# Row maxima copied and applied by constant selector matmuls, VectorE's long steps in a fixed phase, 4-bit weights read as fp8 without a cast

## The edit

The maxima are copied as they come out of the transpose (`mts`, 64x128), and the spreading moves to TensorE: for each of four rows i a constant selector `sel[:, i, :]` (weights, 32x128, -1 in row i) multiplies `mts`, 8 matmuls of 128 columns for the 2 of 512. The split bytes are read by the FFN matmuls directly as fp8, so that a nibble v counts as v/512; the factor XS = 512 is put into the normalised tokens and taken out of keys' and queries' product, values and the rank-16 path. `split`, the reciprocal and the two halves of the output product of `attn_out`, and GpSimd's `add_og` are placed at fixed phases of the period.

```diff
+XS = 512.0
+AT_LONG = 8
+def phased(s, phase, period=HP):
+    return s + (S0 + phase - s) % period
...
 def low_slot(u):
     ready = unit_end(u) + 6
+    if u % MT == MT - 2:
+        return phased(ready, 0) if ready < S0 + HP * (NH - 1) else unit_end(u) + 18
...
 def dequant_slot(n):
     nb, c = divmod(n, 8)
-    return 512 * (nb - 1) + (60, 160, 260, 360, 462, 474, 486, 500)[c]
+    b = 512 * (nb - 1)
+    if c < 4:
+        return phased(b + 60 + 100 * c, AT_LONG)
+    return phased(b + 457, AT_LONG) + HP * (c - 4)
 
 def og_slot(m):
-    return S0 + HP * (16 * m + 17) + 45
+    return S0 + HP * (16 * m + 20) + AT_LONG
 
 def direct(u):
-    return low_slot(u) + 7 > og_slot(u % MT) + 40
+    return low_slot(u) + 7 > og_slot(u % MT) + 2 * HP + 35
...
-    _a = max(og_slot(_u % MT) + 8, _s + 16)
+    _a = max(og_slot(_u % MT) + 2 * HP, _s + 16)
     if _add:
         _a = max(_a, _add[-1] + 4)
+    _a = phased(_a, HP + 7, 2 * HP)
...
-        ffw = sb("ffw", [128, 3, 4, 2048], FP8, TB)
-        ffw8 = sb("ffw8", [128, 3, 4, 2048], U8, TB)
+        ffw = sb("ffw", [128, 3, 4, 2048], U8, TB)
...
                 if m == 0 and q == 0:
-                    e.wait_ge(s_fq, 8 * nb + c + 1)
+                    e.wait_ge(s_dq, 8 * nb + c + 1)
...
-                               ffw[:, hb % 3, c % 4, q * 512:(q + 1) * 512],
+                               ffw[:, hb % 3, c % 4, q * 512:(q + 1) * 512].bitcast(FP8),
...
-                for j in (2 * hh, 2 * hh + 1):
-                    ins = e.matmul(ps[:, j * 512:(j + 1) * 512], ones[32 * j:32 * j + 32, :],
-                                   rmx[32 * j:32 * j + 32].rearrange("p i e -> p (i e)"),
-                                   start=False, stop=True, skip_group_check=True)
+                if H == 0:
+                    e.wait_ge(s_sel, 16)
+                for i in range(4):
+                    for j in (2 * hh, 2 * hh + 1):
+                        ins = e.matmul(ps[:, j * 512 + i * 128:j * 512 + (i + 1) * 128],
+                                       sel[32 * j:32 * j + 32, i, :], mts[32 * j:32 * j + 32, :],
+                                       start=False, stop=True, skip_group_check=True)
...
-                e.tensor_tensor(rmx[p0:p0 + 64], mt.unsqueeze(1).broadcast_to([64, 4, 128]),
-                                mask[p0:p0 + 64, 4:8].unsqueeze(2).broadcast_to([64, 4, 128]),
-                                ALU.mult).then_inc(s_r, 1)
+                e.tensor_copy(mts[p0:p0 + 64, :], mt).then_inc(s_r, 1)
...
-            def attn_out(m):
+            def attn_recip(m):
                 e.wait_ge(s_od, 16 * (m + 1))
                 e.reciprocal(ods[:, 8, :], ods[:, 8, :]).then_inc(s_og, 1)
-                e.wait_ge(s_og, 2 * m + 1)
+
+            def attn_out(m, half):
+                e.wait_ge(s_og, 3 * m + 1)
...
+                d = slice(64 * half, 64 * half + 64)
+                e.tensor_tensor(og.rearrange("p (d h) -> p d h", h=8)[:, d, :],
+                                ods[:, 0:8, d].rearrange("p h d -> p d h"),
+                                ods[:, 8, d].unsqueeze(2).broadcast_to([128, 64, 8]),
                                 ALU.mult).then_inc(s_og, 1)
...
-                    attn_out(m)
+                    attn_recip(m)
+                for half in range(2):
+                    m = hit(s, og_slot(0) + HP * (half + 1), 16 * HP, MT)
+                    if m is not None:
+                        attn_out(m, half)
...
-            for n in range(8):
-                cast(n)
...
-                if s - 7 in DEQ_AT:
-                    cast(DEQ_AT[s - 7])
```

More of the change, by code:

```diff
@@ L136, in build_program @@
     identin = nc.dram_tensor("identin", [128, 128], BF16, kind="ExternalInput").ap()
-    maskin = nc.dram_tensor("maskin", [128, 8], BF16, kind="ExternalInput").ap()
+    maskin = nc.dram_tensor("maskin", [128, 4], BF16, kind="ExternalInput").ap()
+    selin = nc.dram_tensor("selin", [128, 512], BF16, kind="ExternalInput").ap()
     lscin = nc.dram_tensor("lscin", [17, 1], F32, kind="ExternalInput").ap()
@@ L175, in build_program @@
         mx = sb("mx", [128, 2, 128], BF16, TB + 35328)
-        rmx = sb("rmx", [128, 4, 128], BF16, TB + 35840)
+        sel = sb("sel", [128, 4, 128], BF16, TB + 35840)
         et = sb("et", [128, 2048], BF16, TB + 36864)
@@ L190, in build_program @@
         ident = sb("ident", [128, 128], BF16, TB + 80384)
-        ones = sb("ones", [128, 128], BF16, TB + 80640)
-        mask = sb("mask", [128, 8], BF16, TB + 80896)
+        mts = sb("mts", [128, 128], BF16, TB + 80640)
+        mask = sb("mask", [128, 4], BF16, TB + 80896)
         bvs = sb("bvs", [128, 8], F32, TB + 80928)
@@ L243, in build_program @@
         s_dq = sem("dq")
-        s_fq = sem("fq")
         s_fr = sem("fr")
@@ L254, in build_program @@
         s_y = [sem("y0"), sem("y1"), sem("y2")]
+        s_sel = sem("sel")
         s_kl = [sem("kl0"), sem("kl1")]
@@ L347, in sp_prog @@
                 kq_store(n)
-            e.wait_ge(s_bias, 3)
+            e.wait_ge(s_bias, 4)
             wq_load(0)
@@ L407, in sp_prog @@
             kq_load(0)
+            e.dma_start(out=sel.rearrange("p i e -> p (i e)"), in_=selin).then_inc(s_sel, 16)
             v_load(0)
@@ L430, in sp_prog @@
                     if m >= 1:
-                        e.wait_ge(s_og, 2 * m)
+                        e.wait_ge(s_og, 3 * m)
                     e.dma_start(out=ods.rearrange("p h d -> p (h d)"),
                                 in_=od[m * 128:(m + 1) * 128, :]).then_inc(s_od, 16)
-                m = hit(s, og_slot(0) + 12, 16 * HP, MT)
+                m = hit(s, og_slot(0) + 2 * HP + 6, 16 * HP, MT)
                 if m is not None:
-                    e.wait_ge(s_og, 2 * (m + 1))
+                    e.wait_ge(s_og, 3 * (m + 1))
                     e.dma_start(out=ogd[m * 128:(m + 1) * 128, :], in_=og).then_inc(s_ogs, 16)
@@ L656, in values @@
                         e.wait_ge(s_zero, 2)
-                        e.wait_ge(s_ones, 2)
+                        e.wait_ge(s_ones, 1)
                     else:
@@ L747, in split @@
                 src = raw[:, n % 2, :].bitcast(U8)[:, 0:4096:4]
-                e.tensor_scalar(ffw8[:, hb % 3, c % 4, 0:1024], src, 4, None,
+                e.tensor_scalar(ffw[:, hb % 3, c % 4, 0:1024], src, 4, None,
                                 ALU.logical_shift_right)
-                e.tensor_scalar(ffw8[:, hb % 3, c % 4, 1024:2048], src, 15, None,
+                e.tensor_scalar(ffw[:, hb % 3, c % 4, 1024:2048], src, 15, None,
                                 ALU.bitwise_and).then_inc(s_dq, 1)
@@ L763, in dve_prog @@
             e.wait_ge(s_bk, 16)
-            e.tensor_copy(bias[:, 0:2, :].rearrange("p a n -> p (a n)"),
-                          bkraw).then_inc(s_bias, 1)
+            e.tensor_scalar(bias[:, 0:2, :].rearrange("p a n -> p (a n)"), bkraw, XS, None,
+                            ALU.mult).then_inc(s_bias, 1)
             for m in range(MT + 2):
@@ L776, in dve_prog @@
             e.wait_ge(s_bias, 2)
-            e.tensor_tensor(bias[:, 2:4, :].rearrange("p a n -> p (a n)"), bqraw[:, 0:1024],
-                            bqraw[:, 1024:2048], ALU.add).then_inc(s_bias, 1)
+            e.tensor_tensor(bqraw[:, 0:1024], bqraw[:, 0:1024], bqraw[:, 1024:2048],
+                            ALU.add).then_inc(s_bias, 1)
+            e.wait_ge(s_bias, 3)
+            e.tensor_scalar(bias[:, 2:4, :].rearrange("p a n -> p (a n)"), bqraw[:, 0:1024],
+                            XS, None, ALU.mult).then_inc(s_bias, 1)
             i = 0
@@ L843, in add_low @@
                                 ALU.add).then_inc(s_t2, 1)
-            def attn_out(m):
+            def attn_recip(m):
                 e.wait_ge(s_od, 16 * (m + 1))
                 e.reciprocal(ods[:, 8, :], ods[:, 8, :]).then_inc(s_og, 1)
-                e.wait_ge(s_og, 2 * m + 1)
-                if m >= 1:
+            def attn_out(m, half):
+                e.wait_ge(s_og, 3 * m + 1)
+                if m >= 1 and half == 0:
                     e.wait_ge(s_ogs, 16 * m)
@@ L853, in attn_out @@
                         e.wait_ge(s_fx, n_fix)
-                e.tensor_tensor(og.rearrange("p (d h) -> p d h", h=8),
-                                ods[:, 0:8, :].rearrange("p h d -> p d h"),
-                                ods[:, 8, :].unsqueeze(2).broadcast_to([128, 128, 8]),
+                d = slice(64 * half, 64 * half + 64)
+                e.tensor_tensor(og.rearrange("p (d h) -> p d h", h=8)[:, d, :],
+                                ods[:, 0:8, d].rearrange("p h d -> p d h"),
+                                ods[:, 8, d].unsqueeze(2).broadcast_to([128, 64, 8]),
                                 ALU.mult).then_inc(s_og, 1)
@@ L885, in act_prog @@
                     e.wait_ge(s_eps, 1)
-                e.activation(std, mv[:, 1:2], AF.Sqrt, bias=epsc).then_inc(s_sq, 1)
+                e.activation(std, mv[:, 1:2], AF.Sqrt, bias=epsc,
```

(18 more changed lines are left out.)

## The computation

```python
xn = _layernorm(x, axis=-1)
# attention among the 32 heads of ONE token (D = 128 positions, 32 heads, 8 kv heads repeated 4 times)
q = einsum('bse,edh->bsdh', xn, Wq) + bq;  k, v likewise, then repeated
scores = einsum('bsdh,bseh->bsde', q, k) / sqrt(128)      # 128 x 128 for each token
attn = softmax(scores, axis=-1)
a = einsum('bsde,bseh->bsdh', attn, v).reshape(x.shape)
# FFN: one 4096 x 4096 linear with 4-bit weights, per-output scale and zero, and a rank-16 addition
W = nibbles(qweight) * scales[:, None] + zeros[:, None]
f = xn @ W.T + (xn @ lora_A.T) @ lora_B.T * 2.0
out = x + a + f
```

## The kernel as it stood

| what | before |
|---|---|
| time, median of 3 runs | 2182.52 us (2180.08 to 2423.36) |
| profiled execution, its own time | 2170.67 us |
| its span (slowest core; the cores: 2140.1 to 2169.1) | 2169.1 us |
| TensorE matmul busy | 1940.7 us, 89% |
| VectorE busy | 1070.3 us, 49% |
| ScalarE busy | 570.7 us, 26% |
| GpSimd busy | 606.1 us, 28% |
| granted TensorE clock, by core | 0.962 to 0.969 |
| chain that ended last, by engine | PE 67%, DMA 18%, DVE 6%, issue 4% |

### Profiler output for the unedited kernel

How to read it: one execution, slowest core, us unless ns; L and a number is a source line. 1 busy time by engine, 2 the same in 40 slices (tenths; PEclk the granted TensorE clock), 3 DMA queues, 4 the chain that set the end, 5 groups by cost and what they waited for, 6 DMA issues and landing times.

```text
span 2169.1 us, 34863 instructions; the slowest of 8 cores (2140.1 to 2169.1 us)
## 1 busy us (share of the span) xinstructions
PE 1940.7 (89%) x11776; PEld 814.5 (38%) x11776; DVE 1070.3 (49%) x1337; ACT 570.7 (26%) x562; POOL 606.1 (28%) x560
## 2 busy tenths in 40 slices
PE   0889797997999999999999999998999999889998
PEld 0444243433444444433333333333333333333343
DVE  2765242432004211466666666765666666756521
ACT  1655000000100001233333333432433433423300
POOL 0000000000000000243343444453455455555443
PEclk9999898988999999999999999999999999999999
DMA  8566958888017711234444444443544544554442
GB/s 202 194 219 188 231 197 205 267 256 267 20 59 230 241 39 49 79 107 119 117 121 127 127 127 136 131 133 116 165 131 127 171 137 131 162 163 135 140 140 68
DMA packets 183293, 324.07 MB, mean 149 GB/s; under 512 B 76626, under 2 KB 104530, under 8 KB 169682
## 3 DMA queue, kind: packets, MB, share of 16 engines
q1 hardware_dynamic: 138624, 282.71, 41.0%
q0 software_dynamic: 4112, 25.45, 6.0%
q10 hardware_dynamic: 40386, 13.69, 2.7%
HBM read 254.41 MB, written 84.41 MB: 156 GB/s over the span
## 4 chain that ended last, share of the span: by engine, by line
PE 67%; DMA 18%; DVE 6%; issue 4%; ACT 2%; POOL 2%; SPq 1%; DVEq 0%; POOLq 0%; ACTq 0%
PE pd L595 34%; PE ps L529 11%; PE ps L551 9%; DMA out<-fy 3%; PE ps L621 3%; DMA wraw<-wq 3%; PE pa L663 2%; DMA vd<-stg 2%; DMA xt<-xin 2%; DMA lsc<-lscin 2%; PE ps L643 1%; ACT xns L893 1%; DMA kd<-stg 1%; PE ps L509 1%; DVE stats L693 1%
## 5 line engine op out<-in xcount | busy, mean ns | idle before, releaser
L595 PE MATMUL pd<-ffw,xnT 128*128 128x512 fp8e4 x4096 | 982.8, 388 | 2.6 <-DVE tt L842 2.4
L595 PEld LDWEIGHTS pd<-ffw,xnT 128*128 128x128 bf16 x4096 | 372.6, 99 | 501.4 <-issue 151.1
L815 DVE TENSOR_REDUCE mx<-ps 128x8 bf16<-128x1024 f32 x256 | 313.0, 1223 | 284.9 <-PE ps L621 284.6
L931 ACT ACTIVATE et<-ps 128x1024 bf16<-128x1024 f32 x256 | 261.5, 1021 | 663.9 <-PE ps L643 663.9
L529 PE MATMUL ps<-ring,xnT 128*128 128x512 bf16 x1536 | 338.0, 383 | 22.8 <-DVE stg L716 18.3
L551 PE MATMUL ps<-xnT,ring 128*128 128x512 bf16 x1024 | 232.7, 391 | 39.3 <-ACT stg L908 23.8
L1010 POOL TENSOR_TENSOR qbd<-qst,mask 128x512 bf16<-128x512 bf16 x128 | 133.1, 1040 | 384.7 <-PE ps L643 384.7
L529 PEld LDWEIGHTS ps<-ring,xnT 128*128 128x128 bf16 x1536 | 151.1, 99 | 209.3 <-issue 32.3
L825 DVE TENSOR_TENSOR rmx<-ps,mask 64x512 bf16<-64x512 bf16 x256 | 175.6, 686 | 97.1 <-PE ps L630 95.2
L1018 POOL TENSOR_TENSOR xr<-xr,tt 128x512 f32<-128x512 f32 x128 | 170.4, 1333 | 135.4 <-DVE tt L842 135.4
L716 DVE TENSOR_TENSOR stg<-ps,bias 128x512 bf16<-128x512 f32 x64 | 43.8, 690 | 319.4 <-PE ps L529 230.7
(11 more groups left out here) (57 smaller groups left out, 1174.9 us busy)
## 6 DMA issues: line engine op xcount, KB each, us to landing
wraw<-wq SPq DMA_DIRECT2D x64, 1024.0 KB, 7.2
xt<-xin SPq DMA_DIRECT2D x16, 2048.0 KB, 9.7
raw<-qt SPq DMA_DIRECT2D x64, 512.0 KB, 4.5
xr<-xin SPq DMA_DIRECT2D x128, 256.0 KB, 3.3
out<-xr SPq DMA_DIRECT2D x128, 256.0 KB, 2.2
fy<-out SPq DMA_DIRECT2D x62, 256.0 KB, 4.1
out<-fy SPq DMA_DIRECT2D x62, 256.0 KB, 3.6
od<-avs ACTq DMA_DIRECT2D x512, 18.0 KB
```

What stands on the lines that cost most here:

```text
L595: ins = e.matmul(pd[u % 3][:, :], xnT[:, k, m * 128:(m + 1) * 128], ffw[:, hb % 3, c % 4, q * 512:(q + 1) * 512], start=(c == 0 and q == 0 ...
L815: e.reduce_max(dst, ps[:, hh * 1024:(hh + 1) * 1024].rearrange("p (j i e) -> p j i e", j=2, i=4), axis=AX.X).then_inc(s_mx, 1)
L931: e.activation(et[:, hh * 1024:(hh + 1) * 1024], ps[:, hh * 1024:(hh + 1) * 1024], AF.Exp, scale=INVSQ).then_inc(s_ex, 1)
```

## On the chip

Run time went down by 5.1%.

| what | before | after |
|---|---|---|
| time, median | 2181.3 us | 2068.43 us (2064.76 to 2073.06) |
| ratio to before, 95% interval | | 0.9487 (0.9459 to 0.9514) |
| profiled execution, its own time | 2170.67 us | 2070.4 us |
| its span | 2169.1 us | 2068.8 us |

Some runs fall into a slower state with a lower granted clock on one die (2423.36 us), and a ratio compares the other runs alone, with runs of the kernel before made at the same time, so that it differs a little from a quotient of medians.

What follows compares the result with a forecast made beforehand. From about 890 us on it took the kernel to be bound by TensorE, busy nine tenths of the time. 2182.5 less 62 us of waits plus 8 us for selector matmuls gave about 2128 us, 8 times in 10 between 2092 and 2172.

Steps and rivals of the forecast that it cites:

- 62 of those 79.7 us of waits: TensorE's waits for spread maxima (47.0 us), block-diagonal keys (21.5) and row maxima (11.2): 62 us expected to go.
- its case for a slower kernel: Eight matmuls in single file cost 59 us, half of 62 us goes as late row maxima stall transposes: 2210 us; slower 0.08.
- 8 us for eight selector matmuls: On TensorE, every period: row groups overlap, eight take about what two take; 0.03 us more allowed, times 256.
- the shorter copy and the new places: VectorE's 686 ns spread becomes a 0.2 us copy; dequantisation and halved 2.06 us output product move behind it; GpSimd's additions behind keys.
- the dropped casts: Casts leave ScalarE, for which TensorE hardly waits: worth nothing by itself.

## Review

### Why the prediction was wrong

The prediction was 2128 us, faster by 2.4%; the kernel took 2068.43 us, faster by 5.1%. Direction and mechanism (long steps that stand ahead of what TensorE waits for) were right, the size was not.

- The main cause of the measured outcome: the long steps of VectorE and GpSimd mostly no longer hold up what TensorE needs next, so most of its waits of several microseconds are gone, and with them the low clock behind most of these. In the stage that FFN and attention share, 103.9 us shorter on the slowest core, TensorE's waits for maxima and keys fell from 79.7 to 19.0 us, and the clock lost there from 37.5 to 6.8 us (time multiplied by what the granted clock lacks to 1.00, added up); small waits fell by 3 us, and 9 us are left.
- The prediction reckoned that 62 of those 79.7 us of waits would go. 60.7 went. It gave no working for the 62, so that the hit is partly luck: the wait for the spread maxima, 47.0 us, went whole, that for GpSimd's keys fell from 21.5 to 2.7 us, and that for the row maxima rose from 11.2 to 16.3 us, as its case for a slower kernel had warned.
- The step that failed: it priced a stall at its own length and nothing behind it, and so left a term of 31 us (37.5 less 6.8) out of the sum. The page before showed a granted clock of 0.96 to 0.97, and the prediction did not ask why. After a stall of 2.65 us that ended at 1267.66 us TensorE ran at half its clock, 0.50, for some 6 us. The proof is a run with added work: ten useless matmuls were put into each of the 15 stalls that the output product makes. Before, the half clock followed 92 of these 120 stalls (15 on each of eight cores); filled, 9 of 120. One such period fell from 9.97 to 7.05 us, and the kernel before became faster, 0.9967 (0.9945 to 0.9989), although VectorE was as late as ever. The Trainium skill has the mechanism: "TensorE: Matmul & The Clock Gate", section "HAM oscillation — how this bites in real kernels", tells of a kernel whose every wait let the clock fall, so that the work behind it began slow; the trace agrees, with 0.50 behind such a wait, though the waits there are of 3 to 5 us and this one is of 2.65.
- It allowed 8 us for eight selector matmuls of 128 columns in place of two of 512. They cost nothing: 0.31 us from their start to the next FFN matmul in both kernels. Row groups (the 32 rows of the array that one such matmul uses) overlapped as forecast, and the eight did not run in single file, which the prediction had named as the strongest way to a slower kernel. "TensorE: Matmul & The Clock Gate" of the Trainium skill, section "The mechanism" of Part 3, says that a weight load is pulled ahead of matmuls in flight when it goes to another row group or to the background weight buffer; the trace agrees: two of the eight loads start 0.22 us before the first of the eight matmuls, under the matmuls of the scores, and the other six start among the eight.
- It named the shorter copy and the new places together, and gave them no shares. The copy with the selectors alone brought 0.5% (0.9949); the new places, with the weights read without a cast, 4.2% when the longer spread was put back (0.9582). The output product's move alone brought 1.8% (0.9818), with the waits for GpSimd's keys left at 27.6 us. Scheduling GpSimd's additions without their fixed phase, and so closer behind their loads, took more than half of the gain away (0.9754, waits for keys 40.6 us); the dequantisation's old slots took 0.5 points (0.9541). Some of these were measured on the kernel before and some on the kernel after, so they need not add up to the 5.1%.
- It gave the dropped casts no worth. That is not shown by a run, as none put them back by themselves. The trace has no wait of TensorE for them before or after, and what the stage takes beyond waits and lost clock is 1153 us before and 1146 after in the mean of the eight cores, so that little is left for them.

What stays open: the casts by themselves; whether GpSimd's additions gain by their place in the period or by their distance from their loads; and what decides whether such a stall costs the clock, since 28 of the 120 did not, some of 2.65 us among them. The filled stalls gave only 7 us because the added matmuls took 34 us where the waits fell by 23, against 15 us of clock that came back (mean of the eight cores).

### What to carry to other kernels

Where several engines walk one schedule in order, put each engine's long steps right behind the instruction that the bottleneck engine waits for, not ahead of it, and start the transfers that they wait for well before. Price a stall of TensorE by its length and by the clock behind it: a stage that TensorE bounds and whose granted clock is below 1.00 can hold a gain that the list of waits does not show. The lost clock is no price by itself: up to the first FFN matmul, where TensorE waits for other things too, the same sum rose from 41 to 63 us on the slowest cores, and that part became only 3.6 us longer.

### What the runs showed of the hardware

- A stall of 2.65 us halved TensorE's granted clock in one place (0.50 from 1267.5 to 1273.5 us), one of 2.54 us at 1575 us left it at 1.00 (the kernel before, both). Length alone does not decide: in the kernel after, a stall of 2.81 us up to 1383.38 us on core 4 was followed by 0.50 (1383.5 to 1386.8 us), and one of 2.81 us up to 1377.56 us on core 0 by 1.00.
- In the kernel after with the dequantisation's old slots ten more stalls of up to 1.2 us on the slowest core went with no more lost clock than without them (0 to 7 us over the eight cores of either).
- Eight matmuls of 128 columns on 32 rows, in two row groups and each with its own weights, took as long as two of 512 columns with two sets of weights, 0.31 us to the next instruction's start.
